# Six shared chunks joined to the residual by VectorE from the bank, and the gathers of four experts ahead

## What was changed

VectorE gets a function `join_shared(c)`, which waits for the down product of chunk c and adds the bank to the residual rows in `x_sb`. It is called once for each of the six chunks in front of the experts, between other VectorE work. ScalarE's copy of those banks into `t_low` and GpSimd's sum of `t_low` and the rows are gone. TensorE waits on the new semaphore `joined` before it writes such a bank again, and so does the store of the rows. `emptied` now counts only the chunks behind the experts. GpSimd gathers the rows of four experts, no longer three, before it begins with the scatters.

```diff
-        AHEAD = 3
+        AHEAD = 4
...
             for c in range(FIRST_ADDED):
-                sp.wait_ge(summed, c + 1)
+                sp.wait_ge(joined, c + 1)
...
-            def add_shared(c):
-                pool.wait_ge(emptied, c + 1)
-                rows = x_sb[:, c * CH:(c + 1) * CH, :]
-                pool.tensor_tensor(rows, rows, t_low[:, c % 2, :, :], ALU.add).then_inc(summed, 1)
-
             lower_unit(2)
             spread_experts()
-            add_shared(0)
             lower_unit(3)
-            add_shared(1)
             lower_unit(4)
-            add_shared(2)
             lower_unit(5)
-            add_shared(3)
...
             for e in range(AHEAD):
                 gather(e)
-                if e < 2:
-                    add_shared(EARLY - 2 + e)
...
                     if k == 0:
-                        at_least(pe, emptied, n - 1)
+                        at_least(pe, joined, n - 1)
...
-                if c < FIRST_ADDED:
-                    if c < 2:
-                        act.wait_ge(t_stored[c], 16 * (NC // TR))
-                    at_least(act, summed, c - 1)
-                    act.activation(t_low[:, c % 2, :, :], given, ACT.Copy).then_inc(emptied, 1)
...
-                    if f == 0 and 2 <= n < EARLY:
-                        empty_bank(n - 2)
...
-                    empty_bank(EARLY - 2)
                     split_unit(EARLY)
-                    empty_bank(EARLY - 1)
...
+            def join_shared(c):
+                dve.wait_ge(down_done, down_count(c + 1))
+                rows = x_sb[:, c * CH:(c + 1) * CH, :]
+                given = bank[4 + c % 2][:, :].rearrange("p (k d) -> p k d", k=CH)
+                dve.tensor_tensor(rows, rows, given, ALU.add).then_inc(joined, 1)
...
             place_choices()
+            join_shared(0)
             gate_slot(2, 3)
             rank_choices()
+            join_shared(1)
             gate_slot(3, 0)
...
             place_lanes(6)
+            join_shared(2)
             gate_slot(5, 0)
...
             gate_slot(5, 2)
+            join_shared(3)
             gate_slot(5, 3)
+            join_shared(EARLY - 2)
             lower_weights(1)
             scale_slots(0)
             lower_unit(EARLY)
...
+            join_shared(EARLY - 1)
```

More of the change, by code:

```diff
@@ L252, in xattn_moe @@
         down_done = sem("down_done")
-        summed = sem("summed")
         zero_ready = sem("zero_ready")
@@ L257, in xattn_moe @@
         emptied = sem("emptied")
+        joined = sem("joined")
         last_copied = sem("last_copied")
@@ L617, in _ @@
             for c in range(FIRST_ADDED, NC - 1):
-                pool.wait_ge(emptied, c + 1)
+                pool.wait_ge(emptied, c - EARLY + 1)
                 add_rows(c * CH, (c + 1) * CH)
@@ L795, in await_down_bank @@
                     else:
-                        pe.wait_ge(emptied, EARLY if k == (EARLY - 1) % 2 else EARLY - 1)
+                        pe.wait_ge(joined, EARLY if k == (EARLY - 1) % 2 else EARLY - 1)
                 elif n < LATE:
@@ L802, in await_down_bank @@
                     else:
-                        pe.wait_ge(emptied, EARLY + n - LATE - 1)
+                        pe.wait_ge(emptied, n - LATE - 1)
             def down(n, k):
@@ L888, in _ @@
                     if k == CH - 1 and not last:
-                        pe.wait_ge(emptied, NC - 1)
+                        pe.wait_ge(emptied, NC - EARLY - 1)
                     for f in (FB - 1,) if last else range(FB - 1):
@@ L998, in empty_bank @@
             def empty_bank(c):
-                n = c if c < EARLY else c + E
+                n = c + E
                 act.wait_ge(down_done, down_count(n + 1))
                 given = bank[4 + n % 2][:, :].rearrange("p (k d) -> p k d", k=CH)
-                if c < FIRST_ADDED:
-                    if c < 2:
-                        act.wait_ge(t_stored[c], 16 * (NC // TR))
-                    at_least(act, summed, c - 1)
-                    act.activation(t_low[:, c % 2, :, :], given, ACT.Copy).then_inc(emptied, 1)
[L1007 to L1010, removed]
+                if c == FIRST_ADDED:
+                    act.wait_ge(x1_stored, 16 * (NC - FIRST_ADDED))
+                act.activation(x_sb[:, c * CH:(c + 1) * CH, :], given, ACT.Copy).then_inc(emptied, 1)
             for n in range(1, UNITS):
```

## What the kernel has to compute

```python
h = _layernorm(x, ln_g, ln_b).reshape(Tn, D)
logits = h @ Wr
top_vals, top_idx = jax.lax.top_k(logits, TOP_K)
...
xe = jnp.zeros((E_ROUTED, CAPACITY, D), h.dtype).at[idx, pos_c].set(h[tok], mode='drop')
a = jnp.einsum('ecd,edf->ecf', xe, W1)
b = jnp.einsum('ecd,edf->ecf', xe, W3)
ye = jnp.einsum('ecf,efd->ecd', jax.nn.silu(a) * b, W2)
...
routed = jnp.zeros((Tn, D), h.dtype).at[tok].add(out_slots)
shared = jax.nn.silu(h @ W1s) * (h @ W3s) @ W2s
out = routed + SHARED_SCALE * shared
...
x = x + _L0_ffn_ref(_layernorm(x, axis=-1), ...)
```

## Where the time went without the edit

| | before |
|---|---|
| time, median of 3 runs (lowest, highest) | 301.7 us (300.74, 303.57) |
| the profiled execution: its own time, its span | 301.82 us, 300.1 us |
| TensorE busy with matmuls | 268.1 us, 89% |
| VectorE busy | 220.9 us, 74% |
| ScalarE busy | 158.0 us, 53% |
| GpSimd busy | 160.2 us, 53% |
| TensorE's share of the chain that ended last | 62% |

### Profiler output for the unedited kernel

One profiled execution on the slowest core, in us unless ns is written; L12 is line 12 of the kernel. 1 busy time (PEld: TensorE's weight loads), 2 busy tenths in 40 slices (PEclk: granted clock), 3 DMA queues, 4 the chain that ended last, 5 costly groups with the idle time before them and its releaser, 6 DMA issues.

```text
span 300.1 us, 11104 instructions
## 1 busy us (share of the span) xinstructions
PE 268.1 (89%) x4585; PEld 224.0 (75%) x4585; DVE 220.9 (74%) x484; ACT 158.0 (53%) x310; POOL 160.2 (53%) x318
## 2 busy tenths in 40 slices
PE   3799998999999999997889997789978998699990
PEld 2467775787777777766668896688868998698890
DVE  4868997999899888989566868977656776465421
ACT  2357777677677777786652264323253443353220
POOL 5355565355545454689371213211885888766643
PEclk9999999999999999999999999999999999999998
DMA  6921333233333331002234011011231333233326
GB/s 181 300 82 40 110 107 106 59 109 108 109 109 107 93 101 47 4 2 74 72 104 121 3 35 35 0 37 38 61 79 36 41 40 46 43 30 27 26 20 70
DMA packets 27890, 21.12 MB, mean 70 GB/s; under 512 B 2544, under 2 KB 24816, under 8 KB 27840
## 3 DMA queue, kind: packets, MB, share of 16 engines
q1 hardware_dynamic: 23072, 17.12, 19.4%
q0 software_dynamic: 4768, 3.28, 8.8%
HBM read 14.23 MB, written 6.16 MB: 68 GB/s over the span
## 4 chain that ended last, share of the span: by engine, by line
PE 62%; DVE 14%; POOL 8%; issue 7%; ACT 3%; DMA 3%; POOLq 0%; DVEq 0%; ACTq 0%
PE turned_probs L670 9%; PE scores L662 7%; PE bank L685 7%; PE turned_probs L814 6%; PE scores L783 5%; PE scores L785 4%; PE scores L784 4%; PE bank L642 4%; PE scores L656 4%; POOL out_rows L611 3%; PE bank L638 3%; POOL shared_room L593 3%; PE bank L639 3%; PE bank L701 2%; DVE gated L1325 2%
## 5 line engine op out<-in xcount | busy, mean ns | idle before, releaser
L988 ACT ACTIVATE silu<-scores 128x512 f32<-128x512 f32 (+1 forms) x60 | 32.3, 540 | 79.3 <-PE scores L785 79.3
L1325 DVE TENSOR_TENSOR gated<-silu,scores 128x512 f32<-128x512 f32 (+1 forms) x60 | 37.0, 616 | 38.8 <-ACT silu L988 37.2
L511 POOL TENSOR_TENSOR k_masked<-qk,slot_mask 128x512 f32<-128x512 f32 x32 | 33.3, 1040 | 51.1 <-issue 35.5
L783 PE MATMUL scores<-unit_parts,w_high 128*128 128x512 f32 (+1 forms) x120 | 48.0, 400 | 6.9 <-DVE unit_parts L1173 3.6
L909 ACT ACTIVATE probs_t<-turned_probs 128x1024 f32<-128x1024 f32 x32 | 32.8, 1024 | 31.4 <-PE turned_probs L670 31.3
L1098 DVE TENSOR_REDUCE row_max<-scores 128x16 f32<-128x1024 f32 x32 | 39.2, 1225 | 12.6 <-PE scores L662 11.5
L814 PEld LDWEIGHTS turned_probs<-w_sb,gated 128*128 128x128 f32 x336 | 43.1, 191 | 3.7 <-DVE gated L1325 1.6
L814 PE MATMUL turned_probs<-w_sb,gated 128*128 128x128 f32 x336 | 44.1, 275 | 1.0 <-DVE gated L1325 1.0
L785 PE MATMUL scores<-unit_parts,w_low 128*128 128x512 f32 (+1 forms) x120 | 43.6, 363 | 0.0
L784 PE MATMUL scores<-unit_parts,w_high 128*128 128x512 f32 (+1 forms) x120 | 43.5, 363 | 0.0
L611 POOL DMA_INDIRECT out_rows<-ye,to_row x21 | 33.1, 1576 | 13.8 <-DMA out_rows<-ye,to_row 6.0
(11 more groups left out here) (190 smaller groups left out, 460.9 us busy)
## 6 DMA issues: line engine op xcount, KB each, us to landing
w_sb<-in_w SPq DMA_DIRECT2D x21, 256.0 KB, 2.9
xc_t<-in_turned SPq DMA_DIRECT2D x32, 128.0 KB, 2.2
out_rows<-x_sb SPq DMA_DIRECT2D x8, 256.0 KB, 2.3
normed<-t_low SPq DMA_DIRECT2D x4, 256.0 KB, 2.7
normed<-shared_room SPq DMA_DIRECT2D x4, 256.0 KB, 2.6
x_sb<-in_x SPq DMA_DIRECT2D x2, 256.0 KB, 3.8
x_sb<-in_x SPq DMA_DIRECT2D x1, 512.0 KB, 5.5
shared_room<-normed,from_row POOLq DMA_INDIRECT x21, 2.6
```

What stands on the lines that cost most here:

```text
L783: pe.matmul(into, w_high[:, m % 2, k, columns], high, start=True, stop=False)
L1325: dve.tensor_tensor(gated[:, n % 2, f, 0:width], silu[:, f % 2, 0:width], bank[2 * (f % 2) + 1][:, 0:width], ALU.mult).then_inc(gated_read ...
```

## Measured

The edit saved 1.5% of the run time.

| | before | after |
|---|---|---|
| median (lowest, highest), 4 runs each | 302.53 us (300.74, 303.57) | 298.26 us (296.74, 299.46) |
| the profiled execution: its own time, its span | 301.82 us, 300.1 us | 299.46 us, 297.5 us |
| TensorE busy with matmuls | 268.1 us, 89% | 270.1 us, 91% |
| VectorE, ScalarE, GpSimd busy | 220.9, 158.0, 160.2 us | 221.1, 155.3, 151.6 us |

The ratio is 0.985 with a 95% interval of 0.9805 to 0.9894: 4.3 us faster. The change run again beside four other kernels gave 297.16 us against 301.72 us, ratio 0.9862 (0.9792 to 0.9933).

A forecast was written before the change was run, and what follows sets the result against it. GpSimd was taken as the limit inside the experts, its gathers and scatters taking 9.5 us against TensorE's 7.2 us; ahead of them its sum stalled VectorE. Sum: 301.7 - 3.2 - 1.0 = 297.5 us, range 295.8 to 299.3 us.

The forecast's parts named there:

- The term for the experts, 3.2 us: Inside the experts: fewer sums and one expert's rows more ahead bring late gathers some 10 us sooner, returning all 3.2 us.
- The scatters keep pace: Inside the experts: GpSimd's scatters, then 7.3 us apart, just keep pace with TensorE, whose undisturbed expert takes 7.2 us.
- The stall of VectorE by GpSimd's sum, 1.0 us: Ahead of the experts: without GpSimd's sum beside VectorE's 64-column comparisons one stall goes, 1.22 - 0.23, about 1.0 us.
- The joins should fit in VectorE's idle time and cost almost nothing: Ahead of the experts: six joins, about 4.1 us on VectorE, fit idle times of 1.0 to 1.58 us before products.
- The way to the other side: Whole kernel: joins cost VectorE 4.1 us, the comparisons' stall stays, scatters become the limit, only 2 us return; 303.8 us.

The follow-up runs named there:

- the second profile of the changed kernel: The changed kernel run again with no edit: 297.16 us against 301.72 us before, ratio 0.9862 (0.9792 to 0.9933).

## Afterwards

### Why the prediction was right, and where its steps were off

The prediction was 297.5 us, 4.2 us off a base of 301.7 us. Measured were 298.26 us and 4.3 us (302.53 us before in four runs), and 4.56 us between two profiles with an undisturbed clock.

**The main cause is the count of experts gathered ahead.** The constant that went from three to four is not quite the number gathered ahead: the loop fetches one more expert's rows before its first scatter, so it is four before and five after, and not three and four as the description of the change has it. In the kernel before, GpSimd gathered four experts' rows, idled 2.11 us for the first scatter, and then alternated three scatters with three gathers, 9.5 us a turn, while TensorE needs 7.2 us for an expert. It fell behind, and TensorE waited for rows 0.89 us and 2.34 us. With one expert more gathered ahead of the first scatter, the sixth and seventh experts' gathers begin at 237.10 and 246.62 us instead of 246.44 and 255.95 us, and both waits are gone. GpSimd's timeline, before and then after:

```profile
230.28 1.63 POOL L611 DMA_INDIRECT out_rows<-ye,to_row  x1 [2.11 <-DVE ye L1409]
...
246.44 1.01 POOL L593 DMA_INDIRECT shared_room<-normed,from_row  x1 [0.30 <-issue]
...
255.95 1.01 POOL L593 DMA_INDIRECT shared_room<-normed,from_row  x1 [0.30 <-issue]
```

```profile
237.10 1.03 POOL L584 DMA_INDIRECT shared_room<-normed,from_row  x1 [0.30 <-issue]
...
246.62 1.22 POOL L584 DMA_INDIRECT shared_room<-normed,from_row  x1 [0.30 <-issue]
```

Setting this constant from three to four in the kernel before, with nothing else changed, shortened the experts' stage from 76.13 to 73.22 us, by 2.91 us. Setting it back to three in the changed kernel, with the joins kept on VectorE, cost 3.4 us (300.56 against 297.16 us), and waits for rows of 0.96 and 2.03 us came back. The 2.91 us is one profile against one; that variant's times scatter too widely to show it by themselves (ratio to before 0.9897, 0.9782 to 1.0013).

**The term for the experts, 3.2 us: right in size, partly wrong in its reason.** Measured were 3.35 us. The step said that two sums gone from between the gathers and one expert more ahead bring the rows sooner, and that the two waits for rows, 3.2 us, return. The count alone brought 2.91 us, and TensorE then waited for no rows, with both sums still between the gathers. The sums cost something else there: they delayed the first scatter by 2 us, and of that 0.36 us reached TensorE through one wait of VectorE for a landed scatter. Without them the experts' stage is 0.44 us shorter. With the sums gone but the constant at three, GpSimd only idled longer ahead of the first scatter, 4.84 us, and the waits for rows were there.

**The scatters keep pace: right.** After the change the first scatters of the last four experts start at 258.03, 265.28, 272.62 and 279.88 us, 7.3 us apart, each behind a wait of 2.0 us for the landing of the one before, beside TensorE's 7.2 us for an expert. Little is left there: 2 us of delay at the first scatter already put 0.33 us of wait on VectorE. The end of the kernel leans on the scatters as well: in the second profile of the changed kernel GpSimd waits 3.24 us for the last scatter to land before it adds the last rows, where before it waited for ScalarE's copy of them. With idle copies and sums put back that wait was 3.46 us, and 11.1 us instead of 10.7 us passed after the last gate product.

**The stall of VectorE by GpSimd's sum, 1.0 us: right in kind.** Two comparisons of 64 columns took 1.22 and 1.31 us beside GpSimd's sum and the instruction behind it, and take 0.19 us each now. One instruction of the stretch still takes 1.36 us, beside the GpSimd instruction that stayed. TensorE's wait there went from 1.56 to 0.48 us. With idle copies and sums put back in the old places of the changed kernel, the comparisons took 1.29 and 1.32 us and the stage ahead of the experts became 1.65 us longer. That is more than 1.0 us because another sum, which took 2.00 us and whose cost the prediction left out, held up a product of 1408 columns (`carried`) too: 1.40 us before, 0.89 us after. These are GpSimd's and VectorE's lines of before and VectorE's of after:

```profile
192.53 2.00 POOL L574 TENSOR_TENSOR x_sb<-x_sb,t_low 128x512 f32<-128x512 f32 x1 [8.51 <-ACT t_low L1006]
193.88 1.40 DVE L1273 TENSOR_TENSOR carried<-at_block,vals 128x1408 bf16<-128x1408 bf16 x1
...
193.46 0.89 DVE L1252 TENSOR_TENSOR carried<-at_block,vals 128x1408 bf16<-128x1408 bf16 x1
```

The Trainium skill, page "SBUF — State Buffer", section "SBUF: two separate sides", says that VectorE and GpSimd share a pair of ports as an exclusive lock, taken by a VectorE instruction in a two-port mode or, against a GpSimd instruction that reads SBUF, one with two SBUF inputs, and that the one that starts second blocks until the other is done. The trace agrees in what it can show: after the change the 64-column product of 1.36 us beside a GpSimd instruction ends at 184.62 us, that instruction at 184.53 us; before, the gate product at 181.02 us, one input of which lies in a bank, kept its 0.69 us and GpSimd's sum, begun beside it at 181.49 us, its 1.29 us.

**"The joins should fit in VectorE's idle time and cost almost nothing": wrong by 0.44 us.** Six joins at 0.68 to 0.69 us ran beside idle time of VectorE, as predicted, and the stage ahead of the experts paid for one of them: it took 0.44 us longer with joins, idle copies and idle sums than the kernel before with its own copies and sums. The join of the third chunk stands behind two lane placements and ended at 203.40 us, while TensorE wanted that bank. TensorE idled 0.16 us and began the down product, from the last matmul ahead of it, 0.55 us later instead of 0.23 us (203.55 - 203.00 against 204.16 - 203.93 us). Those 0.3 us are most of the 0.44 us. What the prediction looked at was whether VectorE had room, not when the bank was wanted. The stage got 1.65 us back from the sums, 0.65 us more than the term of 1.0 us, and paid 0.44 us for the joins. That the two errors nearly cancel, so that 1.21 us stand against 1.0 us, is luck.

**The way to the other side** (the joins cost their full 4.1 us, the stall stays, 2 us return) met in none of its three parts: the joins cost 0.44 us, one of the two stalls went, and 3.35 us returned.

### What to carry to other kernels

Where one queue serves both the loads of later work and the stores of earlier work, look at the idle time just ahead of the first store: loads placed there cost nothing as long as that idle time lasts, and each set of them moves all later loads forward by a turn (here three gathers, and 9.3 us). Taking work off that queue without moving the loads' place in its program only makes it idle longer. An elementwise sum on GpSimd that nothing waits for can still cost the critical path, since short VectorE instructions beside it can take as long as it does; look for VectorE instructions of few columns that take over 1 us.

### What the runs showed of the hardware that was not expected

TensorE's granted clock fell from 2.4 to 1.2 GHz at 225.4 us in the first profile of the changed kernel and stayed there to about 228.8 us, behind idle times of 1.20 and 1.62 us within 8 us. It cost 1.4 us. The profile of the same kernel run again has the same two idle times and no fall there; nor has the kernel before. With the changed kernel's count set back to three the clock fell at the same place of the program and once more after the wait of 2.03 us for rows. The experts' stage took 78.76 us there, 5.98 us more than in the undisturbed profile of the changed kernel; 2.99 us are the two waits for rows, and the other 3.0 us, an estimate from these figures, go to the two falls. So a fall cost about 1.5 us, and it came in some executions only. What decides whether it comes was not tried. The moment at which attention ends differs by up to 2.9 us between profiles (155.98 to 158.88 us for the same product), which is why the stages, and not the spans, were compared.
